# An attention block: squares read in four pieces, and the next batch normalised at other places

**Profile.** One profiled execution on the slowest core, in us unless ns is written; L12 is line 12 of the kernel. 1 busy time (PEld: TensorE's weight loads), 2 busy tenths in 40 slices (PEclk: granted clock), 3 DMA queues, 4 the chain that ended last, 5 costly groups with the idle time before them and its releaser, 6 DMA issues.

```text
span 3080.6 us, 40479 instructions
## 1 busy us (share of the span) xinstructions
PE 2930.0 (95%) x12864; PEld 2383.6 (77%) x12864; DVE 2016.1 (65%) x2581; ACT 1483.8 (48%) x2126; POOL 1946.0 (63%) x1130
## 2 busy tenths in 40 slices
PE   6999999999999999999999999999999999999996
PEld 4778787787877878778787887878778788787885
DVE  6766766667566675766757567576665756767562
ACT  4454544535455453544535445454454544545352
POOL 3675766747567575765757657475675766757564
PEclk9999999999999999999999999999999999999998
DMA  7878879787796877878778787887878779687775
GB/s 251 260 210 257 256 220 280 227 249 241 219 300 205 268 231 218 282 225 269 235 229 267 219 283 215 251 251 243 271 222 250 249 217 300 213 268 231 225 234 169
DMA packets 265782, 747.99 MB, mean 243 GB/s; under 512 B 18720, under 2 KB 18720, under 8 KB 257312
## 3 DMA queue, kind: packets, MB, share of 16 engines
q1 hardware_dynamic: 130320, 477.16, 53.9%
q10 hardware_dynamic: 135312, 268.46, 25.4%
HBM read 437.27 MB, written 308.28 MB: 242 GB/s over the span
## 4 chain that ended last, share of the span: by engine, by line
PE 67%; POOL 11%; DMA 9%; issue 6%; DVE 3%; ACT 3%; ACTq 1%; DVEq 0%; POOLq 0%; SPq 0%
PE ring L775 31%; PE attended L775 19%; PE bank L775 16%; DMA turned<-squares_dram 9%; POOL turned L399 7%; POOL x_in L388 2%; POOL probs L393 2%; DVE neg_max L617 1%; PE ring L816 1%; DVE v_lo L640 1%; ACT turned_hi L484 1%; ACT o_hi L499 1%; ACT probs L478 1%; ACTq L492 1%; ACT q_hi L471 0%
## 5 line engine op out<-in xcount | busy, mean ns | idle before, releaser
L399 POOL TENSOR_TENSOR turned<-turned,turned_hi 128x1024 fp32r<-128x1024 f32 x512 | 1245.2, 2462 | 97.7 <-ACT turned_hi L484 96.9
L393 POOL TENSOR_SCALAR probs<-probs,row_scale 128x1024 f32<-128x1024 f32 x512 | 575.9, 1126 | 989.8 <-DVE row_scale L621 988.3
L478 ACT ACTIVATE probs<-bank,neg_max 128x1024 f32<-128x1024 f32 x512 | 572.1, 1117 | 1051.5 <-DVE neg_max L617 1050.3
L775 PE MATMUL ring<-y_hi,w_now 128*128 128x512 f32 x3072 | 971.3, 390 | 9.7 <-DVE y_lo L612 8.0
L617 DVE TENSOR_REDUCE neg_max<-bank 128x1 f32<-128x1024 f32 x512 | 610.8, 1216 | 248.2 <-PE bank L775 234.4
L775 PEld LDWEIGHTS ring<-y_hi,w_now 128*128 128x128 f32 x3072 | 577.9, 188 | 132.8 <-issue 9.1
L484 ACT ACTIVATE turned_hi<-turned 128x1024 fp32r<-128x1024 f32 x512 | 513.5, 1052 | 221.1 <-DMA turned<-squares_dram 220.4
L625 DVE STREAM_TRANSPOSE blocks<-probs 128x1024 f32<-128x1024 f32 x512 | 602.2, 1219 | 10.2 <-DVE rows L651 7.2
L775 PE MATMUL ring<-y_lo,w_now 128*128 128x512 f32 x1536 | 598.7, 390 | 0.0
L775 PE MATMUL attended<-turned_hi,v_hi 128*128 128x512 f32 x1024 | 420.8, 411 | 83.9 <-POOL turned L399 73.7
L775 PE MATMUL bank<-k_hi,q_hi 128*128 128x512 f32 x1024 | 410.8, 401 | 21.4 <-ACT probs L478 8.6
(11 more groups left out here) (57 smaller groups left out, 2745.9 us busy)
## 6 DMA issues: line engine op xcount, KB each, us to landing
squares_dram<-blocks SPq DMA_DIRECT2D x512, 512.0 KB, 6.6
turned<-squares_dram ACTq DMA_DIRECT2D x256, 1024.0 KB, 10.6
w_now<-w_split_dram SPq DMA_DIRECT2D x62, 1536.0 KB, 8.5
x_in<-x_dram SPq DMA_DIRECT2D x64, 512.0 KB, 7.5
rows<-x_dram SPq DMA_DIRECT2D x128, 256.0 KB, 5.9
out_dram<-rows SPq DMA_DIRECT2D x128, 256.0 KB, 7.8
w_split_dram<-w_now SPq DMA_DIRECT2D x2, 1536.0 KB, 7.0
blocks<-w_qkv_dram SPq DMA_DIRECT2D x2, 768.0 KB, 9.0
```

What stands on the lines that cost most here:

```text
L393: pool.tensor_scalar(probs[:, t, :], probs[:, t, :], row_scale[:, t:t + 1], 1.0, ALU.mult, ALU.mult).then_inc(probs_ready, 1)
L399: pool.tensor_tensor(turned[:, :, pair, :], turned[:, :, pair, :].bitcast(F32), turned_hi[:, :, pair, :].bitcast(F32), ALU.subtract).then_ ...
L478: act.activation(probs[:, t, :], scores_of(t), ACT.Exp, bias=neg_max[:, t:t + 1], accum_out=row_sum[:, t:t + 1]).then_inc(exp_ready, 1)
L775: done = nc.tensor.matmul(psum, left, right, start=(m == 0), stop=(m == final))
```

**Starting point.**

| what | before |
|---|---|
| time, median of 3 | 3077.68 us (3076.01 to 3078.19) |
| profiled execution, its time | 3082.64 us |
| its span | 3080.6 us |
| TensorE busy | 2930.0 us (95%) |
| VectorE busy | 2016.1 us (65%) |
| GpSimd busy | 1946.0 us (63%) |
| ScalarE busy | 1483.8 us (48%) |
| mean granted TensorE clock | 0.981 |
| DMA | 747.99 MB, mean 243 GB/s |

**Computes.**

```python
y = (x - mean) / jnp.sqrt(var + EPS)
y = y * gn_weight[None, :, None, None] + gn_bias[None, :, None, None]
qkv = y.reshape(b, c, s).transpose(0, 2, 1) @ qkv_w.T + qkv_b
attn = jnp.einsum('bhqd,bhkd->bhqk', q, k) * scale
attn = jax.nn.softmax(attn, axis=-1)
o = jnp.einsum('bhqk,bhkd->bhqd', attn, v)
return x + (o.transpose(0, 2, 1, 3).reshape(b, s, c) @ out_w.T + out_b).transpose(0, 2, 1).reshape(b, c, h, w)
```

**Modification.** Turned is read in four loads of 512 KB, one for each pair of key tiles, each with its own semaphore, where it was two loads of 1 MB; a load waits for one pair of the unit before to be attended, where it waited for two. In step 3, the products of mean and variance both stand ahead of the keys, and the mean right after attending. GpSimd's normalise(0) and the gains move ahead of low parts 2 and 3 in step 3, and normalise(2) and (3) move between scalings 1 and 2 in step 4.

```diff
-    before = [("mean", 0, 0)] if s == 3 and not last else []
-    after = [("variance", 0, 0)] if s == 3 and not last else []
-    return turned + before + keys + after + ([("project", 0, m) for m in range(CC)] if s == 7 else [])
+    before = [("mean", 0, 0), ("variance", 0, 0)] if s == 3 and not last else []
+    return turned + before + keys + ([("project", 0, m) for m in range(CC)] if s == 7 else [])
...
                     if scored:
-                        for t in range(TILES):
-                            scale(ahead, t)
+                        scale(ahead, 0)
+                        scale(ahead, 1)
+                    if s == 4 and not last:
+                        normalise(2)
+                        normalise(3)
+                    if scored:
+                        scale(ahead, 2)
+                        scale(ahead, 3)
                     if attends:
                         low_part(here, 0)
                         low_part(here, 1)
-                    if s == 4 and not last:
-                        normalise(2)
-                        normalise(3)
+                    if s == 3 and not last:
+                        gains(b + 1)
+                        normalise(0)
                     if attends:
                         low_part(here, 2)
                         low_part(here, 3)
                     if s == 3 and not last:
-                        gains(b + 1)
-                        normalise(0)
                         normalise(1)
...
             def high_part(b, n, i):
-                act.wait_ge(turned_landed[i // 2][n % 2], landed_by(b, n))
+                act.wait_ge(turned_landed[i][n % 2], landed_by(b, n))
...
                 if n > 0:
-                    act.wait_ge(attend_done, PAIRS * (UNITS * b + n - 1) + 2 * (i + 1))
-                tiles = slice(i * TILES, (i + 1) * TILES)
+                    act.wait_ge(attend_done, PAIRS * (UNITS * b + n - 1) + i + 1)
+                tiles = slice(2 * i, 2 * i + 2)
                 act.dma_start(
                     turned[:, :, tiles, :].rearrange("p a c n -> p a (c n)").bitcast(F32),
-                    squares[n % 4, :, :, i * HALF:(i + 1) * HALF],
+                    squares[n % 4, :, :, i * 2 * P:(i + 1) * 2 * P],
                 ).then_inc(turned_landed[i][n % 2], DMA_DONE)
...
                     if attends:
                         load_turned(b, 0, s)
+                        load_turned(b, 1, s)
                     if scored:
                         exponential(ahead, 0)
                         exponential(ahead, 1)
                     if attends:
-                        load_turned(b, 1, s)
+                        load_turned(b, 2, s)
+                        load_turned(b, 3, s)
                     o_part(b, s - 1)
...
                         inverse(ahead, 0)
                         inverse(ahead, 1)
+                    if results and results[0][0] == "mean":
+                        finish_next()
                     o_part(b, s - 1)
...
                         inverse(ahead, 2)
                         inverse(ahead, 3)
-                    if results and results[0][0] == "mean":
+                    if results and results[0][0] == "variance":
                         finish_next()
...
                     attend_pairs(s - 1, 2)
-                    while results and results[0][0] == "tv":
+                    while results and results[0][0] in ("tv", "mean"):
                         fill(results.pop(0))
```

More of the change, by code:

```diff
@@ L164, in attention_program @@
         w_saved = sem("w_saved")
-        turned_landed = [[sem(f"turned_landed{i}{j}") for j in range(2)] for i in range(2)]
+        turned_landed = [[sem(f"turned_landed{i}{j}") for j in range(2)] for i in range(PAIRS)]
         blocks_saved = [sem(f"blocks_saved{j}") for j in range(2)]
@@ L517, in _ @@
                 high(FIRST, result)
-            load_turned(0, 0, 0)
-            load_turned(0, 1, 0)
+            for i in range(PAIRS):
+                load_turned(0, i, 0)
             for i in range(PAIRS):
```

**After the run.** The edit cost 0.62% of the run time.

| what | before | after |
|---|---|---|
| time, median | 3076.85 us (4 runs) | 3096.23 us (4 runs) |
| ratio, after to before | | 1.0062, 95% interval 1.0049 to 1.0074 |
| span of the profiled execution | 3080.6 us | 3092.7 us |
| TensorE busy | 2930.0 us | 2935.9 us |

The change makes the kernel slower, by 19 us. The two profiled executions lie 12.1 us apart, so the traces show most of the loss, not all of it.

What follows compares the result with a forecast made beforehand. TensorE, busy 95% of the span, was taken as the bound where the change acts, except for a few waits per batch; about three quarters of 87 us, some 65 us, would go: 3012 us, range 2975 to 3072.

Steps and rivals of the forecast that it cites:

- the four pieces change the read little: Read of turned: bytes stay, packets halve in size, a pair lands a little earlier than with a megabyte taking 10.6 us.
- The way to be slower that was named: Read's queue, 25.4% of DMA time, grows by a third; engines saturate, low parts 0.5 us later per unit: 3110 us; slower 0.13.
- three quarters of 87 us of waits: TensorE's waits for low parts (73.7 us) and at the variance product (13.6 us); about three quarters won, some 65 us.
- GpSimd's part: Step 4: two normalisations, 4.38 us, go into GpSimd's 3.78 us idle hole, so low parts begin about 4 us earlier.
- y as a possible next wait: Vectors that make y may become TensorE's next wait, as it arrives sooner; no separate size given.
- The variance: Variance product, queued behind the keys' ring bank, waits thirteen times about 1 us, 13.6 us; it no longer queues there.
- the gains and a normalisation ahead of low parts: Step 3: one normalisation and the gains stand ahead of low parts, about 1 us late after GpSimd's small hole.

**Why the prediction was wrong.**

The forecast was 3012 us, 65 us less; the kernel took 3096.23 us, 19 us more. Two separate things happened, each shown by a run. In order, from 3077 us: the four pieces alone brought the old kernel to 3124.21 us (47 more); mean, variance, gains and a normalisation of step 3 moved as well, to 3097.44 us (27 less); the two normalisations of step 4 moved last, to 3096.23 us (1 less).

**The main cause of the loss: the fourth load is issued in front of o_hi.** The forecast said that the four pieces change the read little, and looked for danger in the DMA engines alone. That step failed. The engines' share stayed (25.4 to 25.7%, with twice the packets), but ScalarE issues the loads itself, in order: the fourth issue takes 1.4 to 1.7 us in four steps of eight, against 0.53 us before, and o_hi, then VectorE's o_lo, its maxima, the scalings and the low parts all come behind it. With the four pieces alone the old kernel took 3124.21 us against 3076.89 us; with the fourth moved behind o_hi, and nothing else, 3066.87 us. In the changed kernel the same move gave 3059.94 us against 3096.23 us, so moving this one load is enough to turn the loss into a gain. The way to be slower that was named, saturated DMA engines at 3110 us, had a like size and the wrong mechanism. Its own working was loose too: 0.5 us for each of 128 units would be 64 us, and 3110 us books half of that without saying why.

**Why no gain stood against it: the wait in step 4 only moved.** The forecast took three quarters of 87 us of waits as won. GpSimd's part was right: the normalisations fit the hole and the low parts come in time. It had named y as a possible next wait, and left a quarter of the sum for it; the step that failed is that size, since it ate the whole term. TensorE's waits for exponentials went from 8.6 to 70.8 us, because the exponentials need maxima that VectorE makes only after four parts of y_lo; with y_lo moved behind the maxima these waits were 8.6 us again. The trace of before held the price: y_lo ran from 1120.32 for 8.39 us, and the exponentials of the next step ran at 1129.88 and 1131.01, while TensorE stood for low parts until 1131.07. So VectorE's chain ended level with GpSimd's. With the two normalisations put back into the changed kernel it took 3097.44 us, the same; with y_lo moved behind the maxima instead 3068.14 us, 28 us less, and then the keys waited for y_lo, 45.2 us more than before.

**The variance.** Its wait of 13.6 us did go, as forecast. What that is worth depends on the loads. With two loads kept and all else changed, waits for q_lo grew from 7.5 to 30.9 us, and the kernel took 3084.6 us, 0.26% more than before. With four loads the variance behind the keys had come to cost 29.2 us, and moving it, together with step 3's normalisation, took 27 us off, as the order above shows. No run moved the variance alone.

**Step 3.** That the gains and a normalisation ahead of low parts would make those late by about 1 us was right in kind: in one batch TensorE stood 0.20 and 0.74 us for low parts of unit 3. When the fourth load was moved behind o_hi, 0.71 us of it stayed at the same place; with the four pieces and without this move, TensorE waited for no low part of unit 3. So it is this move's own cost.

What stays open is why an issue is slow. Of 158 issues that followed the one before within 1.0 to 1.4 us, 74% took more than 0.6 us; of 304 that followed after 2 us or more, 1%. The Trainium skill, Perfetto Trace Analysis, section Summary: the profiler window per engine type, says that the recorded window of such a DMA includes a wait for a lock on the descriptor generator. A lock held by SyncE would be one reading, and the trace does not bear it out: of the 135 slow issues (over 0.6 us) 65 overlapped an issue of SyncE in their first half microsecond, and of the 377 others 214 did. No run here shows the cause. The second load's issue is slow too, 1.6 us in the median in steps 2 and 6, in front of the exponentials, and no run moved it. Nor was the kernel before run with its own second load behind o_hi, so how much of the 36 us is the slow issue and how much the 0.53 us that was always there is not separated.

**What to carry to other kernels.**

Before a wait is booked as won, follow the waiting engine's next few instructions to their releasers in the same trace, and take as gain only the distance to the second latest chain; here it was nearly nothing. A DMA issue stands in the order of the engine that makes it, as o_hi behind the fourth load's 1.66 us shows: splitting a load puts more of them into that order, so look at what stands right behind each, and put the issue behind work that others wait for. The pieces landed earlier (8.2 us after their issue against 10.6), but with nothing else changed they paid only once the last issue was out of the way (3066.87 us, against 3124.21 us with it in front), and how much of those 10 us below the kernel before is the landing is not separated. A stop of TensorE also costs more than its length where the clock falls behind it: half of the 57 us between those two kernels was TensorE's own busy time, at a mean granted clock of 0.983 against 0.976.

**What the runs showed of the hardware.**

VectorE's y_lo and GpSimd's low parts lengthen each other where they meet. The view of y_lo, and of the low parts, in the changed kernel (shortest, median and longest in ns):

```profile
L617 DVE SCALAR_TENSOR_TENSOR y_lo<-x_in,vec,y_hi x64: 1270/1669/3419, 17.6 to 2833.7; 128x1024 fp32r<-128x1024 f32 x64
```

```profile
L398 POOL TENSOR_TENSOR turned<-turned,turned_hi x512: 2344/2412/3414, 73.5 to 3067.3; 128x1024 fp32r<-128x1024 f32 x171
```

And the low parts where y_lo had been moved to a time without them:

```profile
L398 POOL TENSOR_TENSOR turned<-turned,turned_hi x512: 2350/2408/2452, 74.4 to 3039.2; 128x1024 fp32r<-128x1024 f32 x171
```

Where they meet, each takes up to about the other's length more. With y_lo moved behind the maxima no low part took over 2.452 us, and in one batch four y_lo took 5.75 us against 8.88, one of them 2.15 us beside a scaling of GpSimd that took 2.03 us instead of 1.13. Moving the normalisations did not free y_lo: before, its four parts met the normalisations (4.38 us for two) and two low parts (6.60 us for two) and took 8.39 us; after, they met low parts alone and took 8.88 us. The Trainium skill, SBUF — State Buffer, section SBUF: two separate sides, states this as an exclusive lock: of a VectorE operation with two SBUF inputs and a GpSimd operation that reads SBUF, whichever starts first holds the port pair that they share for its whole instruction, and the other waits. The durations here agree: 3.41 us is about one low part of 2.41 us and the end of a y_lo of 1.27 us.
